# A two-layer cross-attention kernel: late output products behind the context product, context products in the banks of layer 0's scores

## The chip, the cores and the metric

One core of one Trainium2 chip runs the whole program. The metric is device time in microseconds (us), the median of three runs. A separate profiled execution gives the trace; its span runs from the first to the last instruction.

## The reference

Eight batches pass through two cross-attention layers. All arithmetic is float32.

```python
# layer 0: x (8, 256, 128) attends to ctx (8, 512, 64)
q, k, v = x @ Wq + bq, ctx @ Wk + bk, ctx @ Wv + bv
w = softmax(q @ k.T * scale, axis=1)        # over the 256 queries
x = layernorm(w @ v + x) * gamma + beta
# layer 1: the result attends to the same ctx
Q, K, V = x @ Wq + bq, ctx @ Wk + bk, ctx @ Wv + bv
w = softmax(Q @ K.T * scale, axis=-1)       # over the 512 keys
out = x + (w @ V) @ Wo + bo
```

## The kernel before, in words

The kernel is a software pipeline over the eight batches, with the program of each engine written out by hand. Every engine runs its own instructions in the order written, and semaphores join the engines. TensorE's loop counts i from -1 to 12, VectorE's from -1 to 13, ScalarE's from -3 to 11, GpSimd's from 0 to 12; in one turn of a loop the steps belong to different batches. "Iteration" below is TensorE's i. Its turns 9 to 12 hold only layer 1's work, but for one product of layer 0 in turn 9.

For a batch b, layer 1 runs through these steps (the call in brackets names batch and, where there is one, half):

- `mm_ynT` (L451) transposes the normalised layer 0 result; ScalarE copies it (L705); `mm_g1` (L458) multiplies it by a fused query-key matrix; ScalarE rounds it to a high part (`round_g1`, L667), VectorE makes the low part (`low_g1`, L799) and repeats the high part (`repeat_g1`, L908).
- `mm_s1(b, n)` (L473, L474) makes the scores of half n, n = 0 or 1, in a PSUM bank of its own. It waits for `repeat_g1(b)`. Half 1 is issued first.
- VectorE takes the negated row maximum (`max1`, L847), ScalarE the exponential (`exp1`, L675), TensorE transposes the weights (`mm_w1T`, L487), ScalarE copies half 0 to SBUF (L682) and VectorE half 1 (L860).
- `mm_r1T(b)` (L505), the context product, multiplies the transposed weights with the context; ScalarE copies the result (`copy_r1T`, L711); `mm_out(b)` (L563), the output product, multiplies that by a fused matrix; VectorE scales it and adds the residual (`write_out`, L870), SyncE stores it.

Batch 7 has a version in two halves at the end (`mm_r1T_7`, L518, `mm_out_7`, L529, `write_out_7`, L880).

PSUM has eight banks. The context product and the output product share bank 7 in every batch but 5 (and 7), so that `mm_r1T(b)` waits on `o_ready`, which counts finished `write_out` steps. Batch 5 uses S0A instead, one of the two banks that layer 0's scores leave free once their last exponential is done (`w0_ready`); S0B is the other.

On TensorE an iteration i from 9 on runs `mm_s1(i-5, 1)`, `mm_w1T(i-6, 0)`, `mm_ynT(i-4)`, `mm_out(i-7)`, `mm_s1(i-5, 0)`, `mm_g1(i-4)`, `mm_r1T(i-6)`, `mm_w1T(i-5, 1)`, each where its batch exists; iteration 9 has `mm_y(7)` (L551) behind `mm_s1(4, 0)`. VectorE's turn for the same scores is numbered one higher and runs `max1(b, 1)`, `write_out(b-2)`, `max1(b, 0)`, then `add_x` (L841, in the turn of iteration 9 only), `low_g1(b+1)` and, at the head of its next turn, `repeat_g1(b+1)`, part of the layer normalisation (`norm`, L889) and `copy_w1T(b)`. In the last turn `write_out(5)` stands behind `max1(7, 0)`.

`mm_w1T(4, 1)` also waits for `add_x(7)`, since layer 0's result for batch 7 lies in the bank into which it writes. GpSimd makes the residual of a batch in two steps (`x1g`, L315, and `x1b`, L319); `x1b(b)` waits for `write_out(b-2)`, and `x1g(b+1)` stands right behind it, or behind the four small instructions of `invert_std` (L300 to L306) where a batch still has them.

Of the kernel before, what the change touches and what calls it, by code (L numbers as in the profile page):

```python
# [27 lines left out]
ACT = mybir.ActivationFunctionType  # L28
AX = mybir.AxisListType

P = 128
B, T, E = 8, 256, 128
M, L = 512, 64
LA = L + 1
NT = T // P
# [22 lines left out]
FP = 1  # L58
# [4 lines left out]
def build(nc, xT, xr, ctxT, ctx, packA, packB, wv0, residual, out):  # L63
    es = ExitStack()
    with es:
        def sb(name, shape, dt=F32):
            return es.enter_context(nc.sbuf_tensor(name, shape, dt))
# [4 lines left out]
        def sem(name):  # L72
            return es.enter_context(nc.semaphore(name))
# [4 lines left out]
        ctx_sb = sb("ctx_sb", [P, B, NM, LA])  # L78
# [17 lines left out]
        Wvo = sb("Wvo", [2 * L, E])  # L96
# [26 lines left out]
        w1T = sb("w1T", [P, 2, NM, T])  # L123
        z1 = sb("z1", [P, 2, NT])
        rz1 = sb("rz1", [P, 2, NT])
        x1g = sb("x1g", [P, 2, NT, E])
        x1b = sb("x1b", [P, 2, NT, E])
        r1T = sb("r1T", [2 * L, 2, T])
        o_sb = sb("o_sb", [P, 2, NT, E])
# [12 lines left out]
        RT, R1T = bank4[0:LA, 0:T], bank7[:, 0:T]  # L142
        Y = bank5[:, 0:T].rearrange("p (n e) -> p n e", n=NT)
        YNT = bank6[:, 0:T]
        OUT = bank7[:, 0:T].rearrange("p (n e) -> p n e", n=NT)

        S0A, S0B = (S0[:, 2 * h:2 * h + 2].rearrange("p c t -> p (c t)") for h in range(2))
        R1T_5, OUT_5 = S0A[:, 0:T], S0A[:, 0:T].rearrange("p (n e) -> p n e", n=NT)
        R1T_7 = (S0B[:, 0:P], S0A[:, 0:P])
        OUT_7 = (bank7[:, 0:E], bank6[:, 0:E])  # L150

# [36 lines left out]
        def two(name):  # L188
            return [sem(f"{name}_{h}") for h in range(2)]
# [6 lines left out]
        g0_mm, g0_h, g0_l, g0_ready = sem("g0_mm"), sem("g0_h"), sem("g0_l"), sem("g0_ready")  # L196
        s0_first, nmax0_first = two("s0_first"), two("nmax0_first")
        s0_mm, nmax0_ready, w0_ready = two("s0_mm"), two("nmax0_ready"), two("w0_ready")
# [11 lines left out]
        r1T_mm, r1T_ready = sem("r1T_mm"), sem("r1T_ready")  # L210
        out_mm, o_ready = sem("out_mm"), sem("o_ready")
# [148 lines left out]
        def _(pe):  # L360
            t = nc.tensor
# [128 lines left out]
            def mm_r1T(b):  # L490

                pe.wait_ge(w1T_ready[0], b + 1)
                pe.wait_ge(w1T_ready[1], b + 1)
                pe.wait_ge(c_in[load_of(b)], 16)
                if b == 5:
                    pe.wait_ge(w0_ready[0], B)
                else:
                    if b >= 1:
                        pe.wait_ge(o_ready, b if b < 6 else 5)
                    pe.wait_ge(g0_l, B - FP)  # L500
                if b >= 1:
                    pe.wait_ge(r1T_ready, b)
                for c in range(NM):
                    half = slice(L * (c % 2), L * (c % 2 + 1))
                    last = t.matmul((R1T_5 if b == 5 else R1T)[half], ctx_sb[:, b, c, 0:L], w1T[:, b % 2, c],  # L505
                                    start=(c < 2), stop=(c >= 2))
                last.then_inc(r1T_mm, 1)

            def mm_r1T_7(n):

                pe.wait_ge(w1T_ready[n], B)
                if n == 1:
                    pe.wait_ge(o_ready, 6)
                else:
                    pe.wait_ge(w0_ready[1], B)
                for c in range(NM):
                    half = slice(L * (c % 2), L * (c % 2 + 1))
                    last = t.matmul(R1T_7[n][half], ctx_sb[:, 7, c, 0:L], w1T[:, 1, c, n * P:(n + 1) * P],  # L518
                                    start=(c < 2), stop=(c >= 2))
                last.then_inc(r1T_7_mm[n], 1)  # L520
# [33 lines left out]
            def mm_out(b):  # L554
                pe.wait_ge(r1T_ready, b + 1)
                if b == 0:
                    pe.wait_ge(prep_act, 3)
                if b != 5:
                    pe.wait_ge(g0_l, B - FP)
                    if b >= 1:  # L560
                        pe.wait_ge(o_ready, b if b < 6 else 5)
                for n in range(NT):
                    last = t.matmul((OUT_5 if b == 5 else OUT)[:, n], r1T[:, b % 2, n * P:(n + 1) * P], Wvo[:, :], start=True, stop=True)  # L563
                last.then_inc(out_mm, 1)

            def if_batch(step, b, *half):
                if 0 <= b < B:
                    step(b, *half)
# [6 lines left out]
            for i in range(-1, B + 5):  # L575
                if_batch(mm_s0, i, 0)
                if i not in (0, 1):
                    if_batch(mm_g0, i + 1)
                if i == -1:
                    mm_g0(1)  # L580
                if i < B:
                    if_batch(mm_w1T, i - 6, 0)
                if_batch(mm_s1, i - 5, 1)
                if i >= B:
                    if_batch(mm_w1T, i - 6, 0)
                if_batch(mm_ynT, i - 4)
                if i < B + 4:
                    if_batch(mm_out, i - 7)
                if_batch(mm_s1, i - 5, 0)
                if i == B + 4:  # L590
                    mm_out(5)
                if i == 3:
                    prepare_values()
                if_batch(mm_y, i - 2)
                if_batch(mm_s0, i, 1)
                if i == 0:
                    mm_g0(2)
                if_batch(mm_g1, i - 4)
                if_batch(mm_r1T, i - 6)
                if_batch(mm_rT, i - 1, 0)  # L600
                if_batch(mm_rT, i - 1, 1)
                if_batch(mm_w1T, i - 5, 1)
                if i == 2:
                    prepare_products()
                if i == 3:
                    prepare_bias()
# [8 lines left out]
        def _(act):  # L615
            a = nc.scalar
# [90 lines left out]
            def copy_r1T(b):  # L707
                act.wait_ge(r1T_mm, b + 1)
                if b >= 2:
                    act.wait_ge(out_mm, b - 1)  # L710
                a.activation(r1T[:, b % 2], R1T_5 if b == 5 else R1T, ACT.Copy).then_inc(r1T_ready, 1)  # L711

            def copy_r1T_7(n):
                act.wait_ge(r1T_7_mm[n], 1)
# [46 lines left out]
        def _(dve):  # L761
            v = nc.vector
# [99 lines left out]
            def write_out(b):  # L862

                dve.wait_ge(out_mm, b + 1)
                dve.wait_ge(x1b_ready, b + 1)
                dve.wait_ge(rz1_ready, b + 1)
                if b >= 2:
                    dve.wait_ge(stored[b % 2], 16 * (b // 2))
                for n in range(NT):
                    last = v.scalar_tensor_tensor(out=o_sb[:, b % 2, n], in0=(OUT_5 if b == 5 else OUT)[:, n], scalar=rz1[:, b % 2, n:n + 1],  # L870
                                                  in1=x1b[:, b % 2, n], op0=ALU.mult, op1=ALU.add)
                last.then_inc(o_ready, 1)

# [41 lines left out]
            def if_batch(step, b, *half):  # L915
                if 0 <= b < B:
                    step(b, *half)

            for i in range(-1, B + 6):
                if_batch(repeat_g1, i - 6)  # L920
                if_batch(norm, i - 5, 0)
                if_batch(variance, i - 4)
                if i == 5:
                    scale_bias()
                if_batch(copy_rT, i - 3)
                if_batch(invert_z1, i - 7)
                if i == 3:
                    round_cT_hl(3)
                if i > 1:
                    if_batch(max0, i - 1, 0)  # L930
                if_batch(copy_w1T, i - 7)
                if i > 2:
                    if_batch(invert_z0, i - 2, 1)
                if_batch(max1, i - 6, 1)
                if i < B + 5:
                    if_batch(write_out, i - 8)
                if i == 5:
                    add_bias_rows()
                if i > 2:
                    if_batch(low_g0, i)  # L940
                if i == 4:
                    scale_weights()
                if_batch(max1, i - 6, 0)
                if i == B + 5:
                    write_out(5)
                if i == 2:
                    invert_z0(0, 1)
                    low_g0(2)
                if i > 1:
                    if_batch(max0, i - 1, 1)  # L950
                if i == -1:
                    round_cT_hl(0)
                if_batch(add_x, i - 3)
                if_batch(invert_z0, i - 1, 0)
                if_batch(low_g1, i - 5)
                if i < 5:
                    if_early(round_cT_h1, i + 1)
                if i == 0:
                    max0_0(0, 0)
                    low_g0(1)  # L960
                    max0_0(0, 1)
                    max0_0(1, 0)
                    max0_0(1, 1)
# [52 lines left out]
```

## Time and profile before

| | us |
|---|---|
| median of 3 runs | 77.25 (77.18 to 77.32) |
| profiled execution, its own time | 76.97 |
| its span | 75.1 |
| TensorE busy in the span | 69.5 (93%) |
| VectorE busy | 61.3 (82%) |
| ScalarE busy | 55.2 (74%) |
| GpSimd busy | 43.3 (58%) |

The profiled execution lies 0.28 us below the median, and 1.87 us of its time lie outside the span. A busy share is an average over the span; it does not say which engine is waited for in one stretch.

### The profile page before, as it was taken

Reading aid. Unit: us, or ns where it says so; the run is one execution under the profiler, and the core shown is the slowest. Engines: PE = TensorE matmul, PEld = TensorE weight load, DVE = VectorE, ACT = ScalarE, POOL = GpSimd, SP = SyncE. Lnnn points to the kernel's source line nnn. Section 1 sums busy time; section 2 is a strip of 40 time slices with the busy share of each in tenths; the row PEclk is TensorE's granted clock in tenths of the full one; section 3 lists DMA queues with packets and bytes.
Section 4 is the critical chain, followed back from the end, with each engine's and each line's share of the span. In section 5 each row is a group of like instructions: output and inputs, shape, how many; then the busy total and the mean of one; then the engine's idle time right before and its main releaser. Section 6 shows DMA issues by size and latency. Waiting matters only on the chain.

```text
span 75.1 us, 1728 instructions
## 1 busy us (share of the span) xinstructions
PE 69.5 (93%) x435; PEld 51.0 (68%) x435; DVE 61.3 (82%) x182; ACT 55.2 (74%) x160; POOL 43.3 (58%) x84
## 2 busy tenths in 40 slices
PE   5969997999989999979999999999999899999970
PEld 4837744888668787757579757947857458486940
DVE  3456985999999999999968997877879988896640
ACT  2429999798998999969985894872476893939420
POOL 5926974396989769969952826633630880611200
PEclk9999999999999999999999999999999999999999
DMA  0798799999961030000000010020020020200222
GB/s 9 219 255 212 175 302 268 230 351 168 305 231 26 28 111 4 0 0 0 9 0 0 12 58 0 0 74 0 9 70 0 0 74 0 67 3 0 79 70 70
DMA packets 6455, 6.55 MB, mean 87 GB/s; under 512 B 685, under 2 KB 5358, under 8 KB 6446
## 3 DMA queue, kind: packets, MB, share of 16 engines
q1 hardware_dynamic: 6062, 5.72, 28.9%
q0 software_dynamic: 160, 0.52, 2.3%
q10 hardware_dynamic: 224, 0.20, 0.8%
q8 instruction: 4, 0.07, 0.3%
q14 instruction: 5, 0.04, 0.2%
HBM read 5.39 MB, written 1.05 MB: 86 GB/s over the span
## 4 chain that ended last, share of the span: by engine, by line
PE 50%; DVE 27%; issue 8%; ACT 6%; DMA 5%; SPq 1%; DVEq 0%; ACTq 0%
PE WT L487 8%; PE WT L539 7%; PE bank L505 5%; DVE nmax L807 5%; DMA xT_sb<-in_xT 5%; PE S L473 4%; PE S L474 4%; PE bank L458 3%; PE bank L563 3%; DVE cT_h L898 3%; DVE stats L829 3%; PE WT L551 2%; DVE g_lq L799 2%; DVE yn L889 2%; PE bank L403 2%
## 5 line engine op out<-in xcount | busy, mean ns | idle before, releaser
L539 PE MATMUL WT<-w,ctxz 128*65 128x256 f32 x64 | 15.4, 383 | 0.1
L539 PEld LDWEIGHTS WT<-w,ctxz 128*65 128x65 f32 x64 | 8.4, 137 | 5.6 <-issue 1.2
L682 ACT ACTIVATE w1T<-WT 128x512 f32<-128x512 f32 x8 | 4.8, 598 | 9.0 <-PE WT L487 9.0
L281 POOL TENSOR_TENSOR cT_hl<-ctxT_sb,cT_h 64x512 fp32r<-64x512 f32 x8 | 10.1, 1266 | 2.1 <-DVE cT_h L898 2.1
L675 ACT ACTIVATE w<-S,nmax 128x512 f32<-128x512 f32 x16 | 11.0, 689 | 0.2 <-DVE nmax L847 0.2
L847 DVE TENSOR_REDUCE nmax<-S 128x1 f32<-128x512 f32 x16 | 10.9, 679 | 0.2 <-PE S L474 0.2
L319 POOL TENSOR_TENSOR x1b<-x1g,bias_bc 128x256 f32<-128x256 f32 x8 | 6.0, 748 | 7.8 <-DVE o_sb L870 7.5
L487 PE MATMUL WT<-ident,w 128*128 128x128 f32 x64 | 9.7, 276 | 0.6 <-DVE rT L904 0.6
L290 POOL TENSOR_TENSOR ctxz<-ctx_sb,rz 128x130 f32<-128x130 f32 x16 | 7.1, 444 | 5.3 <-DVE rz L821 5.3
L487 PEld LDWEIGHTS WT<-ident,w 128*128 128x128 f32 x64 | 7.5, 140 | 3.8 <-issue 2.5
L807 DVE TENSOR_REDUCE nmax<-S 128x2 f32<-128x512 f32 x14 | 9.5, 682 | 0.5 <-PE S L438 0.4
L437 PE MATMUL S<-g_hh,cT_hl 128*128 128x256 f32 x28 | 8.4, 324 | 0.5 <-POOL cT_hl L281 0.5
L473 PE MATMUL S<-cT_hl,g_hh 128*128 128x512 f32 x16 | 7.8, 490 | 0.1
L438 PE MATMUL S<-g_lq,cT_h 97*128 97x256 f32 x28 | 7.3, 282 | 0.0
L647 ACT ACTIVATE w<-S,nmax 128x256 f32<-128x256 f32 x14 | 6.6, 474 | 0.9 <-DVE nmax L807 0.6
L505 PE MATMUL bank<-w1T,ctx_sb 128*64 128x256 f32 x48 | 6.5, 391 | 0.3 <-DVE o_sb L870 0.3
L300 POOL TENSOR_SCALAR var_eps<-mv 128x2 f32<-128x2 f32 x8 | 1.5, 191 | 8.8 <-DVE mv L832 8.8
L649 ACT ACTIVATE w<-S,nmax 128x256 f32<-128x256 f32 x14 | 6.6, 470 | 0.0
L474 PE MATMUL S<-cT_h,g_lq 97*128 97x512 f32 x16 | 6.4, 397 | 0.0
L437 PEld LDWEIGHTS S<-g_hh,cT_hl 128*128 128x128 f32 x28 | 5.3, 190 | 1.3 <-issue 0.9
L860 DVE COPY w1T<-WT 128x512 f32<-128x512 f32 x8 | 5.5, 686 | 0.8 <-PE WT L487 0.8
L315 POOL TENSOR_TENSOR x1g<-yn,res_sb 128x256 f32<-128x256 f32 x8 | 5.8, 727 | 0.0
(106 smaller groups left out, 166.6 us busy)
## 6 DMA issues: line engine op xcount, KB each, us to landing
out<-o_sb SPq DMA_DIRECT2D x7, 128.0 KB, 1.8
ctx_sb<-in_ctx SPq DMA_DIRECT2D x6, 130.0 KB, 4.6
xT_sb<-in_xT SPq DMA_DIRECT2D x6, 128.0 KB, 3.6
x_sb<-in_xr SPq DMA_DIRECT2D x6, 128.0 KB, 4.8
ctxT_sb<-in_ctxT SPq DMA_DIRECT2D x5, 128.0 KB, 3.8
pb<-in_packB SPq DMA_DIRECT2D x1, 306.0 KB, 4.9
ctx_sb<-in_ctx SPq DMA_DIRECT2D x1, 260.0 KB, 6.1
xT_sb<-in_xT SPq DMA_DIRECT2D x1, 256.0 KB, 6.0
```

Source lines behind the costliest of these rows:

```text
L281: pool.tensor_tensor(cT_hl[0:L, b], ctxT_sb[0:L, b * M:(b + 1) * M], cT_h1[0:L, b].bitcast(F32), ALU.subtract).then_inc(cT_ready, 1)
L290: pool.tensor_tensor(ctxz[:, b % 2, tiles], ctx_sb[:, b, tiles], rz0[:, b % 2, tiles, None].to_broadcast([P, 2, LA]), ALU.mult).then_inc(c ...
L437: t.matmul(s0_chunk(b, c), cT_hl[:, b, c * P:(c + 1) * P], g0_hh[:, b % 2], start=True, stop=False)
L438: last = t.matmul(s0_chunk(b, c), cT_h1[:, b, c * P:(c + 1) * P], g0_lq[:, b % 2], start=False, stop=True)
L473: t.matmul(S1[:, n], g1_hh[:, b % 2, n * P:(n + 1) * P], cT_hl[:, b], start=True, stop=False)
L474: t.matmul(S1[:, n], g1_lq[:, b % 2, n * P:(n + 1) * P], cT_h1[:, b], start=False, stop=True).then_inc(s1_mm[n], 1)
L487: last = t.transpose(WT[:, n, c], w1[:, b % 2, n, c * P:(c + 1) * P], ident[:, :])
L505: last = t.matmul((R1T_5 if b == 5 else R1T)[half], ctx_sb[:, b, c, 0:L], w1T[:, b % 2, c], start=(c < 2), stop=(c >= 2))
L539: last = t.matmul(RT, ctxz[:, b % 2, c], w0[:, b % 2, c], start=(c == 0), stop=(c == NM - 1))
L675: a.activation(w1[:, b % 2, n], S1[:, n], ACT.Exp, bias=nmax1[:, b % 2, n:n + 1], accum_out=z1[:, b % 2, n:n + 1]).then_inc(w1_ready[n], 1)
L807: v.tensor_reduce(nmax0[:, b % 2, 2 * h:2 * h + 2], scores, AX.X, ALU.max, negate=True).then_inc(nmax0_ready[h], 1)
L847: v.tensor_reduce(nmax1[:, b % 2, n:n + 1], S1[:, n], AX.X, ALU.max, negate=True).then_inc(nmax1_ready[n], 1)
```

## The change

From iteration 9 on, `mm_out(i-7)` is issued behind `mm_r1T(i-6)` and not ahead of `mm_s1(i-5, 0)`; so is `mm_out(5)` in iteration 12, which stood behind `mm_s1(7, 0)`. The context products of batches 3 to 6 go to S0A, S0B, S0A, S0B in place of bank 7 (batch 5 had S0A already), and wait for layer 0's last exponentials and the previous ScalarE copy instead of for `o_ready`. The output products all go to bank 7. VectorE's `write_out` has one place in every turn: `write_out(5)` goes back between the two `max1` of batch 7.

```diff
-        R1T_5, OUT_5 = S0A[:, 0:T], S0A[:, 0:T].rearrange("p (n e) -> p n e", n=NT)
+        R1T_LATE = (S0A[:, 0:T], S0B[:, 0:T])
...
-                if b == 5:
-                    pe.wait_ge(w0_ready[0], B)
+                if b >= 3:
+                    pe.wait_ge(w0_ready[(b + 1) % 2], B)
                 else:
                     if b >= 1:
-                        pe.wait_ge(o_ready, b if b < 6 else 5)
+                        pe.wait_ge(o_ready, b)
                     pe.wait_ge(g0_l, B - FP)
...
-                    last = t.matmul((R1T_5 if b == 5 else R1T)[half], ctx_sb[:, b, c, 0:L], w1T[:, b % 2, c],
+                    last = t.matmul((R1T_LATE[(b + 1) % 2] if b >= 3 else R1T)[half], ctx_sb[:, b, c, 0:L], w1T[:, b % 2, c],
                                     start=(c < 2), stop=(c >= 2))
...
                 pe.wait_ge(w1T_ready[n], B)
-                if n == 1:
-                    pe.wait_ge(o_ready, 6)
-                else:
-                    pe.wait_ge(w0_ready[1], B)
+                pe.wait_ge(r1T_ready, 6 + (n == 0))
...
-                if b != 5:
-                    pe.wait_ge(g0_l, B - FP)
-                    if b >= 1:
-                        pe.wait_ge(o_ready, b if b < 6 else 5)
+                pe.wait_ge(g0_l, B - FP)
+                if b >= 1:
+                    pe.wait_ge(o_ready, b)
...
-                if i < B + 4:
+                if i < 9:
                     if_batch(mm_out, i - 7)
                 if_batch(mm_s1, i - 5, 0)
-                if i == B + 4:
-                    mm_out(5)
...
                 if_batch(mm_r1T, i - 6)
+                if i >= 9:
+                    if_batch(mm_out, i - 7)
...
-                if i < B + 5:
-                    if_batch(write_out, i - 8)
+                if_batch(write_out, i - 8)
...
                 if_batch(max1, i - 6, 0)
-                if i == B + 5:
-                    write_out(5)
```

TensorE's rows of iteration 10 from `mm_w1T(4, 0)` to the first row of iteration 11, before the change. L563 is the output product of batch 3, L505 the context product of batch 4; S1 holds the scores of layer 1, S0 those of layer 0.

```order
L487 MATMUL WT<-ident,w1 128x128 x4
L451 MATMUL bank6<-ident,yn 128x128 x2
L563 MATMUL bank7<-Wvo,r1T 128x128 x2
L473 MATMUL S1<-cT_hl,g1_hh 128x512
L474 MATMUL S1<-cT_h1,g1_lq 128x512
L458 MATMUL bank6<-ynT,W1 97x256
L505 MATMUL bank7<-w1T,ctx_sb 64x256 x4
L487 MATMUL WT<-ident,w1 128x128 x4
L473 MATMUL S1<-cT_hl,g1_hh 128x512
```

The same stretch of TensorE with the change (lines behind the edited part are numbered four lower, so that L559 is the output product):

```order
L487 MATMUL WT<-ident,w1 128x128 x4
L451 MATMUL bank6<-ident,yn 128x128 x2
L473 MATMUL S1<-cT_hl,g1_hh 128x512
L474 MATMUL S1<-cT_h1,g1_lq 128x512
L458 MATMUL bank6<-ynT,W1 97x256
L505 MATMUL S0<-w1T,ctx_sb 64x256 x4
L559 MATMUL bank7<-Wvo,r1T 128x128 x2
L487 MATMUL WT<-ident,w1 128x128 x4
L473 MATMUL S1<-cT_hl,g1_hh 128x512
```

The output product has moved behind the second half of the scores, `mm_g1` and the context product, to the place ahead of `mm_w1T(5, 1)`.

VectorE's rows with the change that stand against iteration 9: from the first `max1` of batch 4 (L843) to `norm(6, 0)` (L885). L866 is `write_out(2)`, L795 `low_g1(5)`, L904 `repeat_g1(5)`.

```order
L843 TENSOR_REDUCE nmax1<-S1 128x1
L866 SCALAR_TENSOR_TENSOR o_sb<-bank7,rz1,x1b 128x128 x2
L843 TENSOR_REDUCE nmax1<-S1 128x1
L837 TENSOR_TENSOR y<-WT,x_sb 128x256
L795 SCALAR_TENSOR_TENSOR g1_lq<-bank6,bg,g1_hh 97x256
L904 CAST g1_hh<-g1_hh 64x256
L885 TENSOR_SCALAR yn<-y,mv,rstd 128x128
```

This order is that of the kernel before; only the numbers of the lines differ. VectorE's order changes in one place, the last turn, where `write_out(5)` moves ahead of `max1(7, 0)`.

## Rows read from the trace of the kernel before

**Rows 1.** The page, TensorE's busy time and the granted clock in 40 slices.

```profile
PE 69.5 (93%) x435; PEld 51.0 (68%) x435; DVE 61.3 (82%) x182; ACT 55.2 (74%) x160; POOL 43.3 (58%) x84
PEclk9999999999999999999999999999999999999999
```

**Rows 2.** Timeline of TensorE, iteration 9: start us, us, engine, line, output and inputs.

```profile
53.56 0.61 PE L563 MATMUL bank<-Wvo,r1T 128*128 128x128 f32 x4
53.92 0.48 PE L473 MATMUL S<-cT_hl,g_hh 128*128 128x512 f32 x1
...
55.45 1.08 PE L505 MATMUL bank<-w1T,ctx_sb 128*64 128x256 f32 x8
56.47 0.66 PE L487 MATMUL WT<-ident,w 128*128 128x128 f32 x4
57.02 0.50 PE L473 MATMUL S<-cT_hl,g_hh 128*128 128x512 f32 x1
```

**Rows 3.** Timeline, TensorE's weight load and matmuls in iterations 10 and 11.

```profile
59.15 0.25 PEld L458 LDWEIGHTS bank<-ynT,W 128*97 128x97 f32 x2 [0.26 <-ACT ynT L705]
...
60.14 1.08 PE L505 MATMUL bank<-w1T,ctx_sb 128*64 128x256 f32 x8 [0.31 <-DVE o_sb L870]
...
61.89 0.50 PE L473 MATMUL S<-cT_hl,g_hh 128*128 128x512 f32 x1
```

**Rows 4.** Timeline of TensorE, iteration 11 and the first row of iteration 12.

```profile
64.04 0.66 PE L458 MATMUL bank<-ynT,W 128*97 128x256 f32 x2
64.62 1.08 PE L505 MATMUL S<-w1T,ctx_sb 128*64 128x256 f32 x8
...
66.19 0.50 PE L473 MATMUL S<-cT_hl,g_hh 128*128 128x512 f32 x1
```

**Rows 5.** Timeline of TensorE, the end of the program.

```profile
66.76 0.60 PE L487 MATMUL WT<-ident,w 128*128 128x128 f32 x4
...
69.23 1.10 PE L487 MATMUL WT<-ident,w 128*128 128x128 f32 x8
70.16 0.61 PE L563 MATMUL bank<-Wvo,r1T 128*128 128x128 f32 x4
```

**Rows 6.** Timeline of VectorE beside iteration 9.

```profile
54.21 0.61 DVE L870 SCALAR_TENSOR_TENSOR o_sb<-bank,rz,x1b 128x128 f32<-128x128 f32 x2 [0.29 <-PE bank L563]
54.73 0.68 DVE L847 TENSOR_REDUCE nmax<-S 128x1 f32<-128x512 f32 x1
55.33 0.41 DVE L841 TENSOR_TENSOR y<-WT,x_sb 128x256 f32<-128x256 f32 x1
56.16 0.48 DVE L799 SCALAR_TENSOR_TENSOR g_lq<-bank,bg,g_hh 97x256 fp32r<-97x256 f32 x1 [0.42 <-ACT g_hh L667]
...
57.00 0.35 DVE L889 TENSOR_SCALAR yn<-y,mv,rstd 128x128 f32<-128x128 f32 x1
```

**Rows 7.** Timeline of VectorE, later iterations.

```profile
61.09 0.74 DVE L908 CAST g_hh<-g_hh 64x256 fp32r<-64x256 f32 x1
...
65.33 0.48 DVE L799 SCALAR_TENSOR_TENSOR g_lq<-bank,bg,g_hh 97x256 fp32r<-97x256 f32 x1 [0.36 <-ACT g_hh L667]
65.85 0.29 DVE L908 CAST g_hh<-g_hh 64x256 fp32r<-64x256 f32 x1
...
67.87 0.69 DVE L847 TENSOR_REDUCE nmax<-S 128x1 f32<-128x512 f32 x1 [0.22 <-PE S L474]
```

**Rows 8.** Timeline of ScalarE, iteration 12.

```profile
67.40 0.60 ACT L682 ACTIVATE w1T<-WT 128x512 f32<-128x512 f32 x1 [1.16 <-PE WT L487]
...
68.60 0.69 ACT L675 ACTIVATE w<-S,nmax 128x512 f32<-128x512 f32 x1
```

**Rows 9.** Timeline of GpSimd, the residual's two steps.

```profile
53.22 0.73 POOL L315 TENSOR_TENSOR x1g<-yn,res_sb 128x256 f32<-128x256 f32 x1
54.96 0.72 POOL L319 TENSOR_TENSOR x1b<-x1g,bias_bc 128x256 f32<-128x256 f32 x1 [1.01 <-DVE o_sb L870]
...
60.95 0.73 POOL L315 TENSOR_TENSOR x1g<-yn,res_sb 128x256 f32<-128x256 f32 x1
```

More of the change, by code:

```diff
@@ L557, in mm_out @@
                     pe.wait_ge(prep_act, 3)
-                if b != 5:
-                    pe.wait_ge(g0_l, B - FP)
-                    if b >= 1:
-                        pe.wait_ge(o_ready, b if b < 6 else 5)
+                pe.wait_ge(g0_l, B - FP)
+                if b >= 1:
+                    pe.wait_ge(o_ready, b)
                 for n in range(NT):
-                    last = t.matmul((OUT_5 if b == 5 else OUT)[:, n], r1T[:, b % 2, n * P:(n + 1) * P], Wvo[:, :], start=True, stop=True)
+                    last = t.matmul(OUT[:, n], r1T[:, b % 2, n * P:(n + 1) * P], Wvo[:, :], start=True, stop=True)
                 last.then_inc(out_mm, 1)
@@ L710, in copy_r1T @@
                     act.wait_ge(out_mm, b - 1)
-                a.activation(r1T[:, b % 2], R1T_5 if b == 5 else R1T, ACT.Copy).then_inc(r1T_ready, 1)
+                a.activation(r1T[:, b % 2], R1T_LATE[(b + 1) % 2] if b >= 3 else R1T, ACT.Copy).then_inc(r1T_ready, 1)
             def copy_r1T_7(n):
@@ L869, in write_out @@
                 for n in range(NT):
-                    last = v.scalar_tensor_tensor(out=o_sb[:, b % 2, n], in0=(OUT_5 if b == 5 else OUT)[:, n], scalar=rz1[:, b % 2, n:n + 1],
+                    last = v.scalar_tensor_tensor(out=o_sb[:, b % 2, n], in0=OUT[:, n], scalar=rz1[:, b % 2, n:n + 1],
                                                   in1=x1b[:, b % 2, n], op0=ALU.mult, op1=ALU.add)
```

## Prediction

> **What bounds the kernel now.** I read the page first, then the timeline of TensorE behind 52 us, then that of VectorE for the same stretch. The page shows TensorE busy for 69.5 us of 75.1 at the full granted clock in every slice [rows 1]: it is the engine to keep fed. Its timeline from iteration 9 on is nearly without gaps; the one wait there that the change addresses is 0.31 us ahead of the context product of batch 4, for `write_out(3)` [rows 3]. So what the change can win by removing a wait is about 0.3 us. VectorE's timeline shows what it can lose. Right behind `write_out(2)` comes `max1(4, 0)`, then `add_x(7)`, `low_g1(5)`, later `norm` [rows 6], and TensorE's next scores wait for `low_g1` and the `repeat_g1` behind it. VectorE does not overtake: it stands idle for 0.42 us ahead of `low_g1(5)` at 56.16 [rows 6], while `norm(6, 0)`, whose last input of GpSimd was done at 53.22 + 0.73 = 53.95 [rows 9], runs only behind it, at 57.00.
>
> **What the change does.** It adds and removes no instruction. It takes the output product out of the place between the two halves of the scores and puts it behind the context product. But VectorE's `write_out` keeps its place between the two `max1`, and now waits for a product that comes 2.5 us later. Everything behind `write_out` is late with it: the second `max1`, hence `exp1` and `mm_w1T` of half 0; `add_x(7)`, for which `mm_w1T(4, 1)` waits; and `low_g1` and `repeat_g1`, without which the next iteration's scores can't start. That closes a ring in each iteration: scores, context product, output product, `write_out`, `max1`, `low_g1`, `repeat_g1`, scores. I sum it from start to start.
>
> **Iteration 9.** The output product frees 53.56 for `mm_s1(4, 0)`. From there to the context product it took 55.45 - 53.92 = 1.53, and the context product holds TensorE for 56.47 - 55.45 = 1.02 [rows 2]. So the output product starts at 53.56 + 1.53 + 1.02 = 56.11. `write_out` started 54.21 - 53.56 = 0.65 behind it [rows 2, 6]: 56.76, 2.55 later than before. `max1` follows after 0.52, `add_x` after another 0.60 [rows 6], `low_g1` after the 0.41 of `add_x` (ScalarE's `round_g1`, 0.36 earlier than before, is long done): 58.29. `repeat_g1` follows 0.52 behind, the scores 66.19 - 65.85 = 0.34 behind that [rows 4, 7]. `mm_s1(5, 1)` starts at 59.15 instead of 57.02 [rows 2]: **+2.13**. TensorE has only the output product and `mm_w1T(4, 1)` to fill the gap, and the latter waits for `add_x` too.
>
> **Iterations 10 and 11.** From `mm_s1` to `mm_g1` took 64.04 - 61.89 = 2.15 in iteration 11 [rows 3, 4]. The output product lay in it, but taking it out need not shorten it: in iteration 10 `mm_g1`'s weight load waited for ScalarE's copy of `ynT` [rows 3], which does not move. I keep 2.15; the low end is 2.15 - (53.92 - 53.56) = 1.79 [rows 2]. `mm_g1` to the context product is 0.58 [rows 4], then 1.02 to the output product and 0.65 to `write_out`: 4.40 in all. From the start s of `write_out` on: `max1` at s + 0.52, `low_g1` at s + 1.12, `repeat_g1` at s + 1.64, and the scores at s + 1.98.
>
> That last step has two prices. `repeat_g1` took 0.29 us at 65.85 but 0.74 at 61.09 [rows 7], where GpSimd's `x1g` had begun at 60.95 and ended at 61.68 [rows 9]; it ended 0.15 behind that, and the scores began at 61.89 [rows 3]. Which will it be? `x1b` starts 54.96 - 54.82 = 0.14 behind the end of `write_out` [rows 6, 9], at s + 0.75, takes 0.72, and the next `x1g`, whose input is long ready, runs from s + 1.47 to s + 2.20. `repeat_g1` at s + 1.64 falls into it, as at 61.09. It ends at s + 2.20 + 0.15 and the scores start 0.06 later: s + 2.41. (In iteration 9 `x1b(4)` is alone and over by then.) The ring is 4.40 + 2.41 = 6.81. It was 61.89 - 57.02 = 4.87 in iteration 10 and 66.19 - 61.89 = 4.30 in iteration 11 [rows 2 to 4]: **+1.94** and **+2.51**. With the short `repeat_g1` both are 0.43 less.
>
> The Trainium skill ("SBUF — State Buffer", Who interferes with whom) says that a two-port VectorE copy and a GpSimd instruction take one port pair as an exclusive lock, and that issue order decides who is blocked. By that alone the cast would end with `x1g`, 0.15 sooner in each of two rings, and the total below would be 0.3 less; the row's 0.15 is used.
>
> **The end.** Let X be the start of `mm_s1(7, 1)`. `mm_w1T(6, 0)` starts at X + 0.57, its ScalarE copy at X + 1.21 and takes 0.60 [rows 4, 5, 8]; with 0.04 for the signal (from 53.56 + 0.61 to 54.21 [rows 2, 6]) the context product of batch 6 is at X + 1.85, the output product of batch 5 at X + 2.87, `write_out(5)` at X + 3.52, `max1(7, 0)` at X + 4.04. `exp1` starts 68.60 - 67.87 = 0.73 behind [rows 7, 8] and takes 0.69, so `mm_w1T(7, 0)` starts at X + 5.50, and `mm_out(6)` half of 70.16 - 69.23, that is 0.47, later: X + 5.97. From there the end is unchanged, 75.10 - 70.16 = 4.94 [rows 5]. In sum X + 10.91 against 75.10 - 66.19 = 8.91 [rows 4]: **+2.00**.
>
> **Nothing else.** The waits on `w0_ready` are met: layer 0's last exponentials are over before iteration 9. The context product took 1.08 us in bank 7 and in S0A [rows 2, 4], so the place costs nothing. The removed 0.31 us is inside the 4.87 that I compare with. The stores on SyncE come 6.8 us apart and land long before their buffers are needed.
>
> **The sum** is 2.13 + 1.94 + 2.51 + 2.00 = 8.58 us. Made against the profiled execution's own 76.97 it gives 85.55; that execution lay 0.28 below the median, and 77.25 + 8.58 gives **85.8**. Bounds: with 1.79 in two rings and the short `repeat_g1` in both it is 8.58 - 0.72 - 0.86 = 7.0, or 84.2; with a long `repeat_g1` in iteration 9 too, and the full 1.08 for each of four context products, 8.58 + 0.43 + 0.24, or 86.5.
>
> **Rivals.**
> - The clock falls. TensorE would stand idle for some 1.5 to 2 us in each ring; no row shows it at its lower level of 1.2 GHz, and it was at 2.4 throughout, the thin first slices included [rows 1]. If it fell for one ring, TensorE's 0.58 + 1.02 + 0.61 in it and some 1.0 of scores and transposes would double: about +3, 88.8 us. "TensorE: Matmul & The Clock Gate" of the Trainium skill (Part 1) has idleness throttle the array to half its clock; by that rule the time would come out so. Against it: no idle piece here is longer than 2 us, and none in the profile brought the clock down. 7 in 100.
> - The delay is paid only on entering and leaving. If other work covered VectorE's wait in iterations 10 and 11, 2.13 + 2.00 remain: 81.4 us. Against it, the wait lies on the ring, and nothing on the ring may be taken earlier. 8 in 100.
> - Not slower: TensorE's own row of work decides, VectorE's wait is hidden, and the 0.31 us is won: 76.9 us. For it speaks that TensorE is the busiest engine. It decides only if `write_out` comes no later than VectorE's slack ahead of `low_g1`, 0.42 and 0.36 us [rows 6, 7]; it comes 2.5 later. 3 in 100.
> - A wait that I missed, or a ring with parts that overlap more or less than these rows say, for times between or above: 14 in 100.
>
> **The numbers.** 68 in 100 for the forecast, with its own range from the bounds, 84.2 to 86.5. The range reaches a little beyond both, toward the partly covered ring and a clock that falls for part of a ring: 83.8 to 87.2. Its outside holds the two cases below, the clock above. Changes within 0.2% (0.15 us) can hardly be told from none: slower by more has 96 in 100, no change 2, faster 2 (the third rival, split).
>
> **What would show it.** In the profile after: `write_out` waiting about 2 us for the output product in iterations 9 to 12, as VectorE's largest wait; TensorE's scores waiting for `repeat_g1`; starts of `mm_s1(b, 1)` 6.8 us apart; `repeat_g1` at 0.6 to 0.74 us in the last two; no wait for `o_sb` left on the context product; `max1(7, 0)` and `exp1` ahead of the last `mm_w1T`. The prediction is wrong if VectorE runs `max1(b, 0)` ahead of the waiting `write_out`, if TensorE's idle time behind the output product is under 1 us, or if the granted clock falls.

## The result and the profile after

The changed kernel is slower: 86.67 us median of six runs (85.94 to 88.42) against 77.28 (six runs) for the kernel before, a ratio of 1.119 (95% interval 1.114 to 1.124). Ratios here and below leave out executions that lie over 1.5% above the fastest one of the same kernel, here that of 88.42 us. The six runs fall into groups by the granted TensorE clock: 85.94, 85.95 and 86.15 us at a mean clock of 1.00, 87.18 and 87.20 at 0.98, 88.42 at 0.961. The forecast was 85.8; three runs, at the full clock, lie within 0.4 us of it, and the three at a lower clock lie 1.4 to 2.6 above it.

The trace of the changed kernel is that of the run at 0.961: its own time is 88.42 us, its span 86.6. The page, TensorE's busy time and the granted clock in 40 slices (against [rows 1]):

```profile
PE 74.4 (86%) x435; PEld 53.2 (61%) x435; DVE 61.3 (71%) x182; ACT 55.6 (64%) x160; POOL 43.3 (50%) x84
PEclk9999999999999999999999999999999569659999
```

VectorE's 61.3 us are those of before; what grew is its idle time. TensorE's 74.4 us are 4.9 more with no instruction added, and the clock is low in the slices from about 67 to 78 us. The waits behind 52 us, longest first: who waited for whom, us in total, times, longest.

```profile
POOL x1b L319 <- DVE o_sb L866: 18.1, 4, 6.6
DVE o_sb L866 <- PE bank L559: 13.6, 5, 4.1
ACT w L671 <- DVE nmax L843: 10.5, 5, 3.0
...
PE S L473 <- DVE g_hh L904: 3.9, 2, 2.0
```

GpSimd's wait for `write_out` is the longest, but the chain that holds up TensorE runs through the other three. `write_out` waits for the output product (13.6 us, against 0.8 before), ScalarE's exponential for the maximum behind it, TensorE's scores for `repeat_g1` (L904). No wait of the context product for `o_sb` is left. TensorE in iterations 9 and 10 (against [rows 2, 3]), with the first row of iteration 11:

```profile
52.58 0.48 PE L473 MATMUL S<-cT_hl,g_hh 128*128 128x512 f32 x1
...
55.30 1.08 PE L505 MATMUL S<-w1T,ctx_sb 128*64 128x256 f32 x8
56.31 0.71 PE L559 MATMUL bank<-Wvo,r1T 128*128 128x128 f32 x4
58.70 0.63 PE L487 MATMUL WT<-ident,w 128*128 128x128 f32 x4 [1.68 <-issue]
59.37 0.51 PE L473 MATMUL S<-cT_hl,g_hh 128*128 128x512 f32 x1
...
63.12 0.71 PE L559 MATMUL bank<-Wvo,r1T 128*128 128x128 f32 x4
...
66.23 0.50 PE L473 MATMUL S<-cT_hl,g_hh 128*128 128x512 f32 x1 [1.96 <-DVE g_hh L904]
```

From scores to scores iteration 9 took 59.37 - 52.58 = 6.79 us, where it took 57.02 - 52.35 = 4.67 before; iteration 10 took 6.86. TensorE is idle for 1.68 and 1.96 us in them. VectorE over the same stretch (against [rows 6, 7]), then GpSimd's `x1g` beside the last of its rows:

```profile
57.06 0.61 DVE L866 SCALAR_TENSOR_TENSOR o_sb<-bank,rz,x1b 128x128 f32<-128x128 f32 x2 [2.91 <-PE bank L559]
57.59 0.68 DVE L843 TENSOR_REDUCE nmax<-S 128x1 f32<-128x512 f32 x1
...
65.51 0.67 DVE L904 CAST g_hh<-g_hh 64x256 fp32r<-64x256 f32 x1
```

```profile
65.31 0.72 POOL L315 TENSOR_TENSOR x1g<-yn,res_sb 128x256 f32<-128x256 f32 x1
```

`write_out(2)` waits 2.91 us and the second `max1` runs only behind it, though its scores were done three us earlier. `repeat_g1` takes 0.67 us and ends 0.15 behind `x1g`, as in [rows 7, 9].

From iteration 11 on the ring is no longer clean in this run. TensorE's rows there, and two stretches of the view by windows (us, busy time and count of each engine in turn, granted clock, DMA share, GB/s):

```profile
67.38 0.76 PE L473 MATMUL S<-cT_hl,g_hh 128*128 128x512 f32 x1
...
69.47 1.73 PE L505 MATMUL S<-w1T,ctx_sb 128*64 128x256 f32 x8
...
74.24 0.79 PE L473 MATMUL S<-cT_hl,g_hh 128*128 128x512 f32 x1 [1.96 <-DVE g_hh L904]
```

```profile
65.00:72.00 7.00, 5.76 (x27) 3.52 (x28) 2.87 (x8) 3.54 (x9) 1.03 (x2) 0.76 0.06 19
...
78.00:86.60 8.60, 4.50 (x40) 3.27 (x36) 3.19 (x9) 2.20 (x6) 0.72 (x1) 1.00 0.16 48
```

The context product of batch 5 took 1.73 us instead of 1.08. Between 68 and 70 us the granted clock was 0.50, which is the lower level of 1.2 GHz; from 71 to 73 us it was back at 1.00, that is 2.4 GHz, and between 75 and 77 us, in iteration 12, it was 0.50 again. Iteration 11 took 74.24 - 66.23 = 8.01 us.

### The profile page after: what moved, and what is told of

Same layout as the page of the kernel before. It is cut to its first block, busy times and chain, and to the rows that moved or that the text cites. A ratio compares the mean times of both kernels' runs of the same rounds, so it can differ in the third digit from the quotient of the medians.

```text
span 86.6 us, 1726 instructions
## 1 busy us (share of the span) xinstructions
PE 74.4 (86%) x435; PEld 53.2 (61%) x435; DVE 61.3 (71%) x182; ACT 55.6 (64%) x160; POOL 43.3 (50%) x84
## 4 chain that ended last, share of the span: by engine, by line
PE 58%; DVE 25%; issue 9%; ACT 4%; DVEq 0%; ACTq 0%
PE WT L487 7%; PE WT L536 6%; PE S L505 6%; PE S L473 5%; DVE nmax L803 5%; PE bank L559 5%; PE S L474 4%; PE bank L458 4%; PE S L368 4%; PE bank L505 4%; DVE cT_h L894 3%; PE bank L403 2%; DVE nmax L843 2%; PE WT L548 2%; DVE g_lq L795 2%
## 5 line engine op out<-in xcount | busy, mean ns | idle before, releaser
L866 DVE SCALAR_TENSOR_TENSOR o_sb<-bank,rz,x1b 128x128 f32<-128x128 f32 x14 | 4.3, 346 | 13.8 <-PE bank L559 13.8
L487 PE MATMUL WT<-ident,w 128*128 128x128 f32 x64 | 10.2, 283 | 3.9 <-issue 1.7
L473 PE MATMUL S<-cT_hl,g_hh 128*128 128x512 f32 x16 | 8.7, 544 | 4.0 <-DVE g_hh L904 3.9
L487 PEld LDWEIGHTS WT<-ident,w 128*128 128x128 f32 x64 | 8.0, 146 | 6.2 <-issue 3.0
L843 DVE TENSOR_REDUCE nmax<-S 128x1 f32<-128x512 f32 x16 | 10.9, 680 | 0.5 <-PE S L474 0.5
L474 PE MATMUL S<-cT_h,g_lq 97*128 97x512 f32 x16 | 7.0, 440 | 0.0
L473 PEld LDWEIGHTS S<-cT_hl,g_hh 128*128 128x128 f32 x16 | 3.4, 210 | 4.7 <-DVE g_hh L904 4.7
L458 PE MATMUL bank<-ynT,W 128*97 128x256 f32 x16 | 5.5, 426 | 0.3 <-ACT ynT L701 0.3
```

What stands on the lines that cost most here:

```text
L458: t.matmul(G1, W1[:, :], ynT[:, b % 2], start=True, stop=True).then_inc(g1_mm, 1)
L473: t.matmul(S1[:, n], g1_hh[:, b % 2, n * P:(n + 1) * P], cT_hl[:, b], start=True, stop=False)
L474: t.matmul(S1[:, n], g1_lq[:, b % 2, n * P:(n + 1) * P], cT_h1[:, b], start=False, stop=True).then_inc(s1_mm[n], 1)
L487: last = t.transpose(WT[:, n, c], w1[:, b % 2, n, c * P:(c + 1) * P], ident[:, :])
L843: v.tensor_reduce(nmax1[:, b % 2, n:n + 1], S1[:, n], AX.X, ALU.max, negate=True).then_inc(nmax1_ready[n], 1)
```

## The experiments

**The banks alone.** The output products and `write_out(5)` go back to their old places; the context products stay in the banks of layer 0's scores.

```diff
-                if i < 9:
+                if i < B + 4:
                     if_batch(mm_out, i - 7)
                 if_batch(mm_s1, i - 5, 0)
+                if i == B + 4:
+                    mm_out(5)
...
-                if i >= 9:
-                    if_batch(mm_out, i - 7)
...
-                if_batch(write_out, i - 8)
+                if i < B + 5:
+                    if_batch(write_out, i - 8)
...
                 if_batch(max1, i - 6, 0)
+                if i == B + 5:
+                    write_out(5)
```

> The change's banks alone: the output products and write_out(5) stand where they stood before, the context products of batches 3 to 6 go to the banks of layer 0's scores. If the loss comes from write_out waiting in VectorE's queue for a product that is issued late, nothing of it is left: 76.9 to 77.3 us, with the 0.31 us wait ahead of the context product of batch 4 gone. If the banks of layer 0's scores cost something themselves (a wait for layer 0, a slower write), part of the 8.7 us stays: over 78 us.

Measured: 77.19 us, ratio to the kernel before 0.999 (0.997 to 1.002). The whole loss comes from the moved output products and `write_out(5)`, not from the banks. But the 0.31 us is not won either. TensorE from the first scores of batch 5 to those of batch 6, and VectorE's `repeat_g1` for the latter:

```profile
57.31 0.50 PE L473 MATMUL S<-cT_hl,g_hh 128*128 128x512 f32 x1
...
60.05 1.08 PE L505 MATMUL S<-w1T,ctx_sb 128*64 128x256 f32 x8
61.06 0.66 PE L487 MATMUL WT<-ident,w 128*128 128x128 f32 x4
62.18 0.50 PE L473 MATMUL S<-cT_hl,g_hh 128*128 128x512 f32 x1 [0.46 <-DVE g_hh L904]
```

```profile
61.38 0.75 DVE L904 CAST g_hh<-g_hh 64x256 fp32r<-64x256 f32 x1
```

The context product no longer waits 0.31 us as in [rows 3]; the scores behind it now wait 0.46 for `repeat_g1`, which takes 0.75. The wait changed its place: iteration 10 takes 62.18 - 57.31 = 4.87 us, as before.

**`write_out` moved behind `repeat_g1`.** The whole change, but on VectorE `write_out` of batches 2 to 4 stands in the next turn behind `repeat_g1` and `norm`, and `write_out(5)` behind `max1(7, 0)`.

```diff
                 if_batch(norm, i - 5, 0)
+                if i >= 11:
+                    write_out(i - 9)
...
-                if_batch(write_out, i - 8)
+                if i < 10:
+                    if_batch(write_out, i - 8)
...
                 if_batch(max1, i - 6, 0)
+                if i == B + 5:
+                    write_out(5)
```

> The whole change, with one thing moved on VectorE: write_out of batches 2 to 4 stands behind repeat_g1 and norm of the next turn, and write_out(5) behind max1(7, 0). Theory: only the queue behind the waiting write_out costs, so the late output product is then free: 76.8 to 77.4 us. Rival: the late product itself, or its copy and store, holds TensorE up: 84 us or more, with TensorE idle behind the product as in the changed kernel.

Measured: 77.65 us, 1.006 (1.004 to 1.009). Of the loss of 8.7 us (85.95 against 77.28, both at the full clock) 0.5 is left, so the queue behind the waiting `write_out` is the cause; the upper end of what was expected, 77.4, was missed by a little. Where the 0.5 is, TensorE's rows show:

```profile
52.96 0.48 PE L473 MATMUL S<-cT_hl,g_hh 128*128 128x512 f32 x1
...
56.70 0.71 PE L559 MATMUL bank<-Wvo,r1T 128*128 128x128 f32 x4
57.24 0.60 PE L487 MATMUL WT<-ident,w 128*128 128x128 f32 x4
57.60 0.47 PE L473 MATMUL S<-cT_hl,g_hh 128*128 128x512 f32 x1
...
59.71 0.67 PE L458 MATMUL bank<-ynT,W 128*97 128x256 f32 x2 [0.27 <-ACT ynT L701]
...
62.23 0.48 PE L473 MATMUL S<-cT_hl,g_hh 128*128 128x512 f32 x1
...
66.88 0.48 PE L473 MATMUL S<-cT_hl,g_hh 128*128 128x512 f32 x1
...
68.72 1.08 PE L505 MATMUL S<-w1T,ctx_sb 128*64 128x256 f32 x8 [0.21 <-ACT w1T L678]
69.74 0.71 PE L559 MATMUL bank<-Wvo,r1T 128*128 128x128 f32 x4
70.29 1.04 PE L487 MATMUL WT<-ident,w 128*128 128x128 f32 x8
```

From scores to scores, iterations 9 to 11 take 4.64, 4.63 and 4.65 us instead of 4.67, 4.87 and 4.30 [rows 2 to 4]: 0.08 more in all. What is left lies at the end, which takes 76.3 - 66.88 = 9.42 us instead of 8.91. There the output product of batch 5 ran ahead of the last context product, which waits for ScalarE's copy of the weights (0.21 us in the rows above); it now runs behind it, and the last transposes start 70.29 - 66.88 = 3.41 us behind the scores instead of 69.23 - 66.19 = 3.04 [rows 4, 5]. In iterations 10 and 11 `mm_g1` waits 0.27 us for ScalarE's copy of `ynT`, now that the output product is gone from the place ahead of the scores. This trace is of a run of 78.07 us, above the median; of its 1.2 us more span than before, 0.6 lie ahead of iteration 9, where nothing was changed.

**`write_out` only behind the second `max1`.** The whole change, with `write_out` of batches 2 to 5 one place later, still ahead of `add_x` and `low_g1`.

```diff
                 if_batch(max1, i - 6, 0)
+                if i >= 10:
+                    write_out(i - 8)
```

> The whole change, with write_out of batches 2 to 5 behind the second max1 but still ahead of add_x, low_g1 and repeat_g1. If the scores' ring through low_g1 and repeat_g1 decides, as the prediction has it, it stays, shorter by one max1: 1.53 + 1.21 + 1.78 in iterations 9 to 11 and 0.4 at the end, about 82 us. If what counts is the second max1 with its exponential and transposes, it comes back to 77 to 78 us.

Measured: 82.45 us, 1.068 (1.063 to 1.073), near what the ring through `low_g1` gives, and far from 77 to 78. TensorE's first scores of batches 5, 6 and 7:

```profile
58.90 0.51 PE L473 MATMUL S<-cT_hl,g_hh 128*128 128x512 f32 x1
...
65.09 0.50 PE L473 MATMUL S<-cT_hl,g_hh 128*128 128x512 f32 x1 [1.28 <-DVE g_hh L904]
...
71.27 0.50 PE L473 MATMUL S<-cT_hl,g_hh 128*128 128x512 f32 x1 [1.28 <-DVE g_hh L904]
```

The ring is 6.19 and 6.18 us; 4.87 + 1.21 = 6.08 was expected. All four of its runs had a clock of 1.00.

**TensorE kept busy.** The whole change, with 12 products of ones in each idle stretch, whose results nothing uses.

```diff
+                if i == 9:
+                    keep_busy(12, S0B[:, 0:T])
                 if_batch(mm_w1T, i - 5, 1)
+                if 10 <= i <= 12:
+                    keep_busy(12, R1T_LATE[i % 2])
```

> The whole change, with 12 products of ones added in each of TensorE's idle stretches of iterations 9 to 12 (ahead of the half-1 transposes in iteration 9, behind them in 10 to 12), into a free bank; their results are not used. If TensorE's idle time is what brings its granted clock down in some executions, the clock is 1.00 in every run and all runs lie at 85.8 to 86.3 us. If the clock falls for another reason, runs of 87 to 88.5 us at a clock of 0.96 to 0.98 stay. If the fillers don't fit into the idle time, all runs are slower than 86.3 us.

Measured: 86.15 us, 1.117 (1.113 to 1.120); the six runs lie between 86.03 and 86.41, five at a clock of 1.00 and one at 0.997. Its trace is the changed kernel's ring without the clock's part:

```profile
56.99 1.50 PE L368 MATMUL S<-const-bfloat16-1.0 128*128 128x256 bf16 x12
...
59.50 0.50 PE L473 MATMUL S<-cT_hl,g_hh 128*128 128x512 f32 x1
...
66.36 0.49 PE L473 MATMUL S<-cT_hl,g_hh 128*128 128x512 f32 x1 [0.62 <-DVE g_hh L908]
...
73.22 0.50 PE L473 MATMUL S<-cT_hl,g_hh 128*128 128x512 f32 x1 [0.62 <-DVE g_hh L908]
```

Both rings are 6.86 us, and from 73.22 to the end of the span, 84.3, it is 11.1. Of 16 runs of the three kernels with idle stretches of 1.6 to 2.0 us (this change and the next two experiments) eight had a mean clock of 0.961 to 0.98; of the six with the stretches filled none had, and of the four of the experiment above, with stretches of 1.1 to 1.3 us, none. These counts are small, and the filled kernel ran on another chip than the next two experiments. On the chip of those two, five of their ten runs had the lower clock, and none of 47 runs of the kernel before and of the two kernels with a hold but without idle stretches lay under 0.994. So it is something in the changed program that lets the clock fall; that it is the idle time fits all of these runs, but is not shown beyond that.

**`write_out(5)` back behind `max1(7, 0)`.** The rest of the change stays.

```diff
-                if_batch(write_out, i - 8)
+                if i < B + 5:
+                    if_batch(write_out, i - 8)
...
                 if_batch(max1, i - 6, 0)
+                if i == B + 5:
+                    write_out(5)
```

> The whole change, but write_out(5) stays behind max1(7, 0) as in the kernel before. The prediction puts 2.00 us on the end, where max1(7, 0) waits behind write_out(5); with that wait gone the end is to take about as long as in the run with write_out moved in every iteration (9.4 us from the first scores of batch 7), 1.6 us less than 11.1: 84.3 us at a clock of 1.00. If the end is held up by the late product itself, 85.9 us stays.

Measured: 84.54 us in the run at a clock of 1.00, 85.84 at 0.997, 85.07 and 85.11 at 0.98; the ratio is 1.098 (1.090 to 1.106). At a clock of 1.00 that is 1.4 us less than the changed kernel's 85.95. The end shortened as expected. In the trace, of a run at 0.98 whose low clock lies earlier, in iteration 10, these are TensorE's first scores of batch 7 and the output product of batch 6, in a span of 83.3:

```profile
73.86 0.50 PE L473 MATMUL S<-cT_hl,g_hh 128*128 128x512 f32 x1 [1.96 <-DVE g_hh L904]
...
78.24 0.68 PE L559 MATMUL bank<-Wvo,r1T 128*128 128x128 f32 x4
```

83.3 - 73.86 = 9.44 us, against 84.3 - 73.22 = 11.08 with the wait: some 1.6 us of the loss are `max1(7, 0)` behind `write_out(5)`.

**GpSimd held back, in the changed kernel.** `x1g` of batches 6 and 7 waits for `repeat_g1` of the same batch.

```diff
+                if b >= 6:
+                    pool.wait_ge(g1_ready, b + 1)
                 for n in range(NT):
                     pool.wait_ge(yn_ready[n], b + 1)
                 pool.tensor_tensor(x1g[:, i], ...
```

> The whole change, with GpSimd's x1g of batches 6 and 7 held back until repeat_g1 of the same batch is done. If the long repeat_g1 (0.67 us in the changed kernel's trace) comes from x1g running beside it, it takes 0.29 us in iterations 10 and 11 and each ring is 0.4 us shorter: 85.2 us at a clock of 1.00, against 85.95. If the length has another cause, 85.9 us stays. Runs in which the clock falls lie 1 to 2.5 us above either.

Measured: 86.54 us, 1.116 (1.108 to 1.125). The total can't tell it from the changed kernel: three of its six runs had a clock near 0.98 (86.41, 86.67 and 87.33 us), and the three others still spread, 85.24 at 0.996, 85.91 and 88.08 at 1.00; the kernel before, run beside it at the full clock, spread from 76.5 to 80.4. Its trace, from the run of 85.24 us, does tell. VectorE's `repeat_g1` and GpSimd's `x1g` behind it, then TensorE's scores of batches 5, 6 and 7:

```profile
65.47 0.29 DVE L906 CAST g_hh<-g_hh 64x256 fp32r<-64x256 f32 x1
```

```profile
65.83 0.74 POOL L317 TENSOR_TENSOR x1g<-yn,res_sb 128x256 f32<-128x256 f32 x1 [0.52 <-DVE g_hh L906]
```

```profile
59.32 0.51 PE L475 MATMUL S<-cT_hl,g_hh 128*128 128x512 f32 x1
...
65.81 0.49 PE L475 MATMUL S<-cT_hl,g_hh 128*128 128x512 f32 x1 [1.58 <-DVE g_hh L906]
...
72.28 0.51 PE L475 MATMUL S<-cT_hl,g_hh 128*128 128x512 f32 x1 [1.57 <-DVE g_hh L906]
```

`repeat_g1` is back at 0.29 us, and the rings are 6.49 and 6.47 instead of 6.86.

**The same hold with the banks alone, and with the kernel before.** The same two added lines go into those two kernels.

> The change's banks alone, with GpSimd's x1g of batches 6 and 7 held back until repeat_g1 of the same batch is done. In the run with the banks alone TensorE no longer waited for write_out (0.31 us) but for a repeat_g1 of 0.75 us (0.46 us ahead of the scores of batch 6). If the banks' gain was lost to that, it now shows: 76.6 to 76.8 us. If the banks gain nothing in any case, 77.2 us.

> The kernel before with only GpSimd's x1g of batches 6 and 7 held back until repeat_g1 of the same batch is done. The scores of batch 6 then start when TensorE's transposes ahead of them end, some 0.15 to 0.2 us sooner, while the 0.31 us wait for write_out stays: 77.0 to 77.1 us. If the hold does all of what the banks with the hold do, it is as fast as that run, 76.7 us.

Measured: the banks with the hold 76.85 us, 0.993 (0.989 to 0.997), a little faster than the kernel before; the kernel before with the hold 76.99 us, 0.997 (0.993 to 1.001), which can't be told from no change. The two intervals overlap, so the totals don't show what the banks add to the hold. VectorE's rows in the former, for `repeat_g1(6)` and `norm(7, 0)`, and TensorE's scores of batches 5 and 6 with the weight load for the latter; then the same scores in the kernel before with the hold:

```profile
61.51 0.29 DVE L906 CAST g_hh<-g_hh 64x256 fp32r<-64x256 f32 x1
61.83 0.87 DVE L887 TENSOR_SCALAR yn<-y,mv,rstd 128x128 f32<-128x128 f32 x1
```

```profile
57.44 0.50 PE L475 MATMUL S<-cT_hl,g_hh 128*128 128x512 f32 x1
...
61.85 0.19 PEld L475 LDWEIGHTS S<-cT_hl,g_hh 128*128 128x128 f32 x1 [0.24 <-DVE g_hh L906]
61.85 0.50 PE L475 MATMUL S<-cT_hl,g_hh 128*128 128x512 f32 x1
```

```profile
57.33 0.50 PE L475 MATMUL S<-cT_hl,g_hh 128*128 128x512 f32 x1
...
61.88 0.48 PE L475 MATMUL S<-cT_hl,g_hh 128*128 128x512 f32 x1
```

The wait of 0.46 us ahead of the scores of batch 6 is gone, but their weight load still waits 0.24 for `repeat_g1`, which ends at 61.51 + 0.29 = 61.80. Iteration 10, 4.87 us before the change and with the banks alone, takes 61.88 - 57.33 = 4.55 with the hold alone and 61.85 - 57.44 = 4.41 with both: the hold gives 0.32, and the banks 0.14 on top of it, less than 0.31 since `repeat_g1` is still what comes last. `x1g` now lengthens `norm`, 0.87 instead of 0.35 us. So one more kernel with the banks held only `x1g(6)` back, until that `norm` was done.

```diff
+                if b == 6:
+                    pool.wait_ge(yn_ready[0], B)
```

> The change's banks alone, with GpSimd's x1g of batch 6 held back a step further, until VectorE's norm(7, 0) is done, so that x1g delays neither repeat_g1(6) nor norm(7, 0) (0.87 instead of 0.35 us in the run before). TensorE is without a wait there already, so if TensorE bounds the stretch it is as fast as the shorter hold, 0.5 us under the kernel before: 76.7 us. If VectorE's delay still counted, it is 0.3 to 0.5 us faster than the shorter hold.

Measured: 76.81 us, 0.994 (0.991 to 0.996). No difference from the shorter hold is seen: the delay of `norm`, which stands behind `repeat_g1`, is covered.

## Why the prediction was right, and where it was not

- **What bounds it.** The forecast that VectorE does not overtake the waiting `write_out`, and that the delay closes a ring through `low_g1` and `repeat_g1`, held. Moving `write_out` out of the way brought back all but 0.5 us; moving it by one `max1` shortened the ring by 0.7.
- **Iteration 9.** Forecast +2.13; 6.79 - 4.67 = 2.12. That it fits to 0.01 is luck: inside it two pieces were off against each other. `write_out` began 57.06 - 56.31 = 0.75 behind the product's start instead of 0.65, and `low_g1` 0.33 behind `add_x` instead of 0.41.
- **Iterations 10 and 11.** Forecast 6.81 each; 6.86 at the full clock (with TensorE kept busy). The 2.15 from scores to `mm_g1` was rightly kept: with the product gone, `mm_g1` waits 0.27 us for ScalarE and it is 61.51 - 59.37 = 2.14. The term that was too small is again the 0.65 from the product to `write_out`, 63.88 - 63.12 = 0.76 here; behind the context product the output product's own row is 0.71 us, and not the 0.61 of [rows 2].
- **The long `repeat_g1`.** Forecast to fall into `x1g` and to cost 0.43 per ring; holding `x1g` back took 0.37 and 0.39 off. The lock of the Trainium skill ("SBUF — State Buffer", Who interferes with whom) fits this as far as it goes: beside `x1g` the cast is long, and with `x1g` kept back until it is done it takes 0.29. That issue order decides who is blocked is not shown: in the banks with the hold `norm` begins at 61.83, 0.05 ahead of `x1g` by the trace, and is the one that is long. Nor does the lock alone make the cast end with `x1g`, as the prediction had it, since a cast that is blocked throughout would still have its own work to do. Its end came 0.15 behind `x1g`, so the row's figure was the right one to use.
- **The end.** Forecast X + 10.91, a loss of 2.00; 11.08 with TensorE kept busy, a loss of about 2.2. Here too `write_out(5)` starts 0.75 behind the product. That 0.2 and the rings' 0.1 make most of the difference between 85.8 and the 86.15 of that run.
- **The step that failed is the clock.** The prediction gave a fall 7 in 100, with the reason that no idle piece of before had brought the clock down. But TensorE's longest wait in that trace is 0.8 us, so it could say nothing of stretches of 1.7 to 2.0. The clock fell in three of the six runs and lifts the median by 0.7 us over 85.95; by the prediction's own sign it was wrong here. The size was off too: about 3 us for one ring were forecast, but 87.18 and 87.20 are 1.2 above 85.95. The traced run, with two falls, is 2.5 above it: iteration 11 took 8.01 - 6.86 = 1.15 more, and from the scores of batch 7 to the end it was 86.6 - 74.24 = 12.36 instead of 11.08. Only a part of each stretch ran at 1.2 GHz. That the median lies in the range is partly luck: with one more run like those of 87.2 it would lie at its upper end. That idleness throttles the array, as the Trainium skill ("TensorE: Matmul & The Clock Gate", Part 1) has it, is in keeping with the counts under "TensorE kept busy". What decides in which execution the clock falls stays open: the idle stretches are in the program of all of them.

## What to carry to other kernels

When a producer is moved later in one engine's program, look at what stands behind its consumer in the other engine's queue, and whether any of that feeds the producer's next turn; here a move of 2.5 us cost 2.0 to 2.6 us in each iteration. A removed wait is a gain only if nothing else is late at the same place: the 0.31 us won nothing until the 0.46 us wait next to it was taken away too, and then only some 0.14 by the rows. A stall on the busy TensorE had two prices here, the idle time itself and a clock that fell in half of the runs, and the second differed from run to run.

## What the runs showed of the hardware that was not expected

- The same program ran at a mean granted clock of 1.00, 0.98 and 0.961 in different executions, at 85.95, 87.2 and 88.4 us. In the profiled one TensorE had been idle for 1.68 and 1.96 us in the two iterations before the first fall; in the kernel with `write_out(5)` moved back a fall came already in iteration 10.
- The same output product (four matmuls) held TensorE for 53.92 - 53.56 = 0.36 us where scores followed it [rows 2] and for 57.24 - 56.70 = 0.54 where transposes did.
- GpSimd's `x1g` also lengthens VectorE's `norm`, from 0.35 to 0.87 us, when the two start within 0.05 us of each other.
